# Normalising and turning all node tiles before the one-hot columns, and a new split of the one-hot columns between two engines

**Profiler page.** The page is one execution under the profiler, slowest core; times in us unless marked ns, Lnnn a source line. Parts: engine busy times, 40 slices in busy tenths (PEclk is TensorE's granted clock), DMA queues, the critical chain, the costliest instruction groups (busy, mean ns, idle before and its releaser), DMA issues. The chain is left out here.

```text
span 1825.4 us, 24810 instructions
## 1 busy us (share of the span) xinstructions
PE 1522.9 (83%) x6797; PEld 905.9 (50%) x6847; DVE 1180.6 (65%) x3023; ACT 558.9 (31%) x1605; POOL 670.6 (37%) x824
## 2 busy tenths in 40 slices
PE   1579898999955999999966748989888989679997
PEld 0244476545542444444435635656555656345554
DVE  8669899599560111111116839988888888479895
ACT  3585420011111000000002116666666666311110
POOL 4000000111012566666304357777767776000000
PEclk9999999999957999999997979999999999789999
DMA  8000000321128666666122112111222133200001
GB/s 322 1 1 0 1 1 1 139 64 36 37 74 316 209 224 212 208 209 212 32 80 88 52 58 58 57 56 56 49 52 52 58 50 44 110 9 12 35 23 43
DMA packets 61209, 152.58 MB, mean 84 GB/s; under 512 B 15737, under 2 KB 26992, under 8 KB 60982
## 3 DMA queue, kind: packets, MB, share of 16 engines
q0 software_dynamic: 22960, 58.07, 11.9%
q1 hardware_dynamic: 23718, 71.25, 10.7%
q10 hardware_dynamic: 14432, 22.16, 3.6%
HBM read 116.83 MB, written 34.43 MB: 83 GB/s over the span
## 5 line engine op out<-in xcount | busy, mean ns | idle before, releaser
L1103 PE MATMUL hidden_ps<-ixing_and_expert_weights,token_turned 128*128 x544 | 237.8, 596 | 0.2
L1426 POOL DMA_INDIRECT left_of_edge<-left_rows,gather_index x200 | 192.6, 963 | 86.6 <-issue 47.2
L1062 POOL DMA_INDIRECT edge_rows<-edge_row,source_i x160 | 189.0, 1181 | 48.8 <-issue 48.8
L1529 ACT ACTIVATE edge_value<-left_of_edge,edge_value 128x64 f32<-128x64 f32 x800 | 195.8, 336 | 0.1
L1177 DVE TENSOR_TENSOR expert_hidden<-hidden_ps,expert_bias 128x512 f32<-128x512 f32 x17 | 11.8, 691 | 258.9 <-PE hidden_ps L1103 258.9
L1103 PEld LDWEIGHTS hidden_ps<-ixing_and_expert_weights,token_turned 128*128 128x128 f32 x544 | 102.7, 191 | 123.5 <-issue 123.5
L610 PE MATMUL chunk_fields<-high_one_hot,low_one_hot 125*128 125x440 f32 x320 | 127.8, 558 | 21.2 <-ACT high_one_hot L542 19.6
L901 PE MATMUL node_product<-mix,ixing_and_expert_weights 128*128 128x512 f32 x320 | 138.9, 593 | 1.9 <-PEq L99 1.9
L1461 DVE TENSOR_REDUCE slot_best<-score_spread_ps 128x4 f32<-128x512 f32 x200 | 136.6, 684 | 4.5 <-PE score_spread_ps L1586 4.3
L1432 POOL TENSOR_TENSOR weighted_message<-leaky_message,att_rows 128x1024 f32<-128x1024 f32 x50 | 117.5, 2350 | 16.1 <-DVE leaky_message L1469 14.7
L1601 PE MATMUL message_ps<-left_of_edge,ident 128*128 128x256 f32 x400 | 122.8, 390 | 0.0
(11 more groups left out here) (347 smaller groups left out, 2611.1 us busy)
## 6 DMA issues: line engine op xcount, KB each, us to landing
ixing_and_expert_weights<-in_L_ffn_w SPq DMA_DIRECT2D x8, 4096.0 KB, 16.4
expert_weight<-in_L_ffn_w POOLq DMA_DIRECT2D x8, 2048.0 KB, 8.9
token_rows<-zeros SPq DMA_DIRECT2D x17, 512.0 KB, 7.4
slot_token<-token_rows ACTq DMA_DIRECT2D x17, 512.0 KB, 3.6
expert_rows<-expert_result ACTq DMA_DIRECT2D x17, 512.0 KB, 2.7
x_nodes<-in_x SPq DMA_DIRECT2D x9, 512.0 KB, 8.5
out<-x_nodes SPq DMA_DIRECT2D x9, 512.0 KB
expert_bias<-in_L_ffn_b SPq DMA_DIRECT2D x8, 512.0 KB, 17.4
```

Source lines behind the costliest of these rows:

```text
L1062: pool.indirect_dma_start(out=edge_rows, in_=c.edge_row[:, j, :], in_offset=None, out_offset=bass.IndirectOffsetOnAxis(ap=c.edge_address[: ...
L1103: ins = pe.matmul(hidden_ps[:, j, cols], token_turned[:, j, k, :], weight1[:, buffer, k, cols], start=(k == 0), stop=(k == KT - 1))
L1426: pool.indirect_dma_start(out=left[:, j, k, :], out_offset=None, in_=left_rows, in_offset=bass.IndirectOffsetOnAxis(ap=index[:, j, k:k + 1 ...
L1529: ins = nc.scalar.mul(value[:, j % B2, k, h, 0:HW], left[:, j, k, h * HW:(h + 1) * HW], value[:, j % B2, k, h, HW:HW1])
```

**Timings so far.**

| | us |
|---|---|
| median of 3 runs (1832.16 to 1838.05) | 1832.44 |
| profiled execution, time | 1827.89 |
| profiled execution, span | 1825.4 |
| busy in the span: TensorE / VectorE / ScalarE / GpSimd | 1522.9 / 1180.6 / 558.9 / 670.6 |
| first matmul of a column starts at | 60.26 |
| `low_one_hot` of the last column is begun at | 210.6 |
| ScalarE idle ahead of its first column, from about 37.5 | 18.05 |
| ScalarE idle while it waited for the second tile's power on GpSimd | 9.29 |
| the largest VectorE operations between the columns (L704, L153, L170, L174, L175), together | 12.2 |

**Reference program.**

```python
# x: (1250, 1024); src, dst: (20000,); edge_weight: (20000,)
def _layernorm(x, axis=-1, eps=1e-05):
    m = jnp.mean(x, axis=axis, keepdims=True)
    v = jnp.var(x, axis=axis, keepdims=True)
    return (x - m) / jnp.sqrt(v + eps)

def _L0_gnn_ref(x, nnz_weight, bias, edge_index):
    row, col = (edge_index[0], edge_index[1])
    W = jnp.zeros((OUTDIM, INDIM), dtype=nnz_weight.dtype).at[row, col].add(nnz_weight)
    return x @ W.T + bias

edge_index = jnp.stack([src, dst])
x = x + _L0_gnn_ref(_layernorm(x), edge_weight, L0_gnn_bias, edge_index)
# then: a top-1 mixture of 8 experts, graph attention over 41,250 edges, an FP4-quantised feed-forward
...
```

**Patch.** ScalarE normalises all ten tiles before its first column. TensorE turns tiles 0 and 1, multiplies the class totals, turns tiles 2 to 7, and then takes the columns, with tile 8 turned behind column 3 and tile 9 behind column 7. The matmul that turns the class owners moves from before column 0 to before column 8. The first twelve columns are made by VectorE alone; from column 12 on ScalarE scales two of every three columns (99 of 160) where it scaled every second one (80).

```diff
--- before.py
+++ after.py
@@ -417,7 +417,9 @@
 def prepare(nc, c, raw, edge_rows, token_rows, mixing, spare):
 
     RING = 8
-    LOCAL_FROM, LOCAL_EVERY, EARLY = 4, 8, 2
+    EARLY, BEFORE, ALONE = 2, 8, 12
+    shared_column = [j >= ALONE and j % 3 != 0 for j in range(EJ)]
+    shared_until = [sum(shared_column[:j]) for j in range(EJ + 1)]
     ROWS_AT, SCANS_AT, TOTALS_AT, PLACES_AT, OWNERS_AT = 24, 44, 50, 64, 84
     with ExitStack() as ctx:
         sb, ps, sem = pools(nc, ctx)
@@ -537,7 +539,7 @@
         @block.scalar
         def _(act):
             def scale_column(j):
-                act.wait_ge(plain_hots, j // 2 + 1)
+                act.wait_ge(plain_hots, shared_until[j + 1])
                 nc.scalar.mul(high_hot[:, j % RING, 1, :], high_hot[:, j % RING, 0, :], raw.weight[:, j:j + 1])
                 nc.scalar.mul(high_hot[:, j % RING, 0, :], high_hot[:, j % RING, 0, :], code[:, j:j + 1]).then_inc(scaled, 1)
 
@@ -563,23 +565,15 @@
                     act.wait_ge(turned, 2 * t + half + 1)
                     nc.scalar.copy(mixing[:, t, half * 4:half * 4 + 4, :], turned_ps[:, half, :, :]).then_inc(taken, 1)
 
-            for t in range(EARLY + 1):
+            for t in range(NT):
                 normalise(t)
                 if t >= 1:
                     take_turned(t - 1)
                 finish(t)
-            done = EARLY + 1
+            take_turned(NT - 1)
             for j in range(EJ):
-                if j % 2 == 1:
+                if shared_column[j]:
                     scale_column(j)
-                if j >= LOCAL_FROM and (j - LOCAL_FROM) % LOCAL_EVERY == 0 and done <= NT:
-                    if done < NT:
-                        normalise(done)
-                    take_turned(done - 1)
-                    if done < NT:
-                        finish(done)
-                    done += 1
-            assert done == NT + 1
 
         @block.tensor
         def _(pe):
@@ -597,21 +591,22 @@
             pe.wait_ge(counted, 1)
             pe.matmul(totals_ps[:, 0:CLASSES], c.before[0:EP, :], class_total[:], start=True, stop=True)
             pe.matmul(totals_ps[:, CLASSES:2 * CLASSES], c.ones[0:EP, :], class_total[:], start=True, stop=True).then_inc(class_totals, 1)
-            pe.wait_ge(owners_counted, 1)
-            pe.matmul(owner_ps, pair_owner[0:NPAIR, :], c.ident[0:NPAIR, 0:NPAIR], start=True, stop=True).then_inc(owners_ready, 1)
-            done = EARLY
+            for t in range(EARLY, BEFORE):
+                turn(t)
             for j in range(EJ):
+                if j == RING:
+                    pe.wait_ge(owners_counted, 1)
+                    pe.matmul(owner_ps, pair_owner[0:NPAIR, :], c.ident[0:NPAIR, 0:NPAIR], start=True, stop=True).then_inc(owners_ready, 1)
                 if j == TOTALS_AT:
                     count_totals(nc, pe, c, k, EP, NT)
-                if j % 2 == 1:
-                    pe.wait_ge(scaled, j // 2 + 1)
+                if shared_column[j]:
+                    pe.wait_ge(scaled, shared_until[j + 1])
                 else:
-                    pe.wait_ge(hots, j // 2 + 1)
+                    pe.wait_ge(hots, j + 1 - shared_until[j + 1])
                 pe.matmul(chunk_ps[:, 0:2 * NCHUNK], low_hot[:, j % RING, :], high_hot[:, j % RING, :, :].rearrange("p v n -> p (v n)"),
                           start=(j == 0), stop=(j == EJ - 1)).then_inc(moved, 1)
-                if j >= LOCAL_FROM and (j - LOCAL_FROM) % LOCAL_EVERY == 0 and done < NT:
-                    turn(done)
-                    done += 1
+                if j in (3, RING - 1):
+                    turn(BEFORE + (0 if j == 3 else 1))
 
         @block.vector
         def _(dve):
```

**After the run.** Faster: a run takes 2.2% less time than it did.

The kernel takes 1791.99 us (median of 4 runs, 1790.12 to 1793.74) against 1832.3 us before: the ratio is 0.9775, 95% interval 0.9749 to 0.98, or 40 us less. Forecast were 13 us less.

| stretch (its last mark, before / after) | before, us | after, us | difference |
|---|---|---|---|
| start to the copy-out of the columns (216.5 / 198.1) | 216.5 | 198.1 | -18.4 |
| to the attention stage's first member matrix (1061.7 / 1045.2) | 845.2 | 847.1 | +1.9 |
| attention, to the first turned mean (1588.7 / 1554.1) | 527.0 | 508.9 | -18.1 |
| output and feed-forward, to the end (1825.4 / 1788.3) | 236.7 | 234.2 | -2.5 |

What follows compares the result with a forecast made beforehand. TensorE's columns were taken to bound the first stage. Adding 15 us at the front and 7 us of new waits, less 37 us, gave about -15 us, taken as -13: 1819 us, range 1812 to 1827.

Steps and rivals of the forecast that it cites:

- Later stages follow a common end and should shift along: All stages after the first: they were expected to move earlier with its end, their own times unchanged.
- 15 us more at the front: First stage: column 8 waits for the last early tile, turned near 81 us instead of starting near 66; about 15 us added.
- 37 us less behind it: First stage's columns: 19.6 us of waits, 9 us of turnings and perhaps 8 us of slow matmuls taken away.
- 7 us of new waits: First stage, around columns 50 to 84: VectorE, sorting between columns, falls behind TensorE; 7 us added.
- the way to slower that was named: First stage: late GpSimd powers make tiles take 9 us, column 8 starts 21 us later, about 1840 us; slower 0.07.
- The waits for ScalarE's scaled columns: First stage: TensorE's 19.6 us of waits for scaled columns, held up behind tile work, would be taken away.
- The turnings: First stage: eight of ten turnings lay between columns at 1.2 us each; about 9 us would be taken away.
- The slow matmuls: First stage: some 11 us went into slower column matmuls on TensorE; perhaps 8 us of it would be taken away.

**Why the prediction was wrong: the direction and the first stage were right, half of the gain was outside the sum.**

**The main cause.** The change made the kernel 40 us faster for two unconnected reasons. The first is the one that it was read for: with all node tiles normalised and turned before column 8, TensorE no longer waits for ScalarE between the columns, and the first stage ends 18.4 us earlier (198.1 us instead of 216.5). The second is the place of code: VectorE's program is 18 instructions shorter ahead of the attention loop, and the loop's five returns cost 0.9 us in all instead of 15.4. With what followed from those pauses that makes the attention stage 18.1 us shorter (508.9 us instead of 527.0). Putting 18 idle instructions back into the changed kernel, in a stage where VectorE waits anyway, took the second part back alone: 1810.65 us, first stage 198.1, attention 527.6. Adding 80 idle instructions to the kernel before gave the second part without the first: 1815.53 us, attention 512.2.

**"Later stages follow a common end and should shift along": the step that failed.** The prediction put the change of every later stage at nothing, by an argument from source. The attention stage's source, data and buffers are the same, and its engines start from a common end, but its instructions are fetched, and what a branch back cost depended on where the loop lay. Four places were run, counted from the place before the change. With the loop 18 instructions earlier (the whole change, and the new split alone) or 80 later, the five returns cost 0.9 to 1.2 us in all and the loop took 337.8 to 338.3 us. At the old place (before, and with 18 idle instructions put back) or 6 later (the early tiles alone) they cost 14.9 to 15.4, and the loop took 355.7 to 355.8. That the stage's start doesn't matter is shown by the halves of the change: with the early tiles alone the stage began at 1052.7 us and took 528.1, with the split alone it began at 1068.5 and took 509.8.

The second gain was luck: nothing in the change aimed at it, and another number of shared columns could have missed it, as the early tiles alone did. With the first stage's 18.4 us alone the time would have been about 1814 us, inside the forecast range of 1812 to 1827.

The hint stood in the profile of before. VectorE idled 15.4 us in five pieces ahead of one line with "issue" as the only releaser of these pieces, and the instruction queue carried 63 packets, 23 of them inside the loop between 1210 and 1468 us. In the changed kernel's trace that queue carries none in the same stretch. The Trainium skill, Runtime: NRT & Kernel Launch, section Instruction fetch mechanics, says that a taken branch whose target isn't in the window of code that the engine holds makes it fetch the target by DMA before it can go on; by that rule, the traces agree: 3.1 us a return, with a packet in each of the five pauses, where it fetches, and no packet and 0.2 us where it doesn't. The window's size in pages is the page's figure and was not measured here.

**Why 15 us of pauses became 18 us.** The pauses at the returns fell from 15.4 to 0.9 us, 14.5 us, and the loop from 355.7 to 338.3 us, 17.4 us. So about 3 us more were lost behind the returns, 0.6 us each; the last 0.7 of the stage's 18.1 us lie outside the loop. TensorE was held up with VectorE: inside the loop its matmuls that spread the scores waited for VectorE's maxima (L1461, L1456 after) as follows, before and after (in total, times, longest):

```profile
PE score_spread_ps L1583 <- DVE slot_best L1461: 15.7, 5, 3.4
```

```profile
PE score_spread_ps L1578 <- DVE slot_best L1456: 1.1, 4, 0.3
```

Windows around the first return, before, show the pause and what came behind it:

```profile
1219.00:1225.00 6.00, 4.04 (x41) 2.71 (x39) 2.86 (x13) 2.55 (x8) 4.28 (x6) 1.00 0.16 46
1225.00:1234.00 9.00, 7.06 (x26) 4.40 (x27) 6.32 (x15) 4.51 (x18) 5.06 (x8) 0.62 0.10 30
```

In the 9 us behind the return TensorE's granted clock was 0.62, so for most of them at the lower of its two levels (1.2 instead of 2.4 GHz). Behind the same return of the changed kernel it was 1.00:

```profile
1206.00:1215.00 9.00, 8.38 (x65) 5.47 (x63) 8.06 (x25) 5.92 (x23) 7.17 (x10) 1.00 0.19 58
```

Not every return shows it so plainly. In the 9 us behind the five returns the clock was 0.62, 0.81, 0.64, 0.62 and 0.81 before, and 1.00, 0.81, 0.81, 1.00 and 1.00 after. How much of the 3 us the clock took, and how much the wait itself, was not told apart.

**The first stage, term by term.** Forecast were 15 us more at the front, 37 us less behind it and 7 us of new waits, together -15, taken as -13; -18.4 was measured.
- Column 8 was put at 81 us, and started at 80.22, some 14 us later than the 66 us that the forecast compares it with. A tile costs ScalarE 5.88 us, forecast 6.0. The powers on GpSimd, the way to slower that was named, were not late again: seven more tiles went through at that pace.
- The waits for ScalarE's scaled columns, 19.6 us, went to 0.3.
- The turnings, 1.04 us each, no longer lie between the columns behind column 8: 8.3 us for eight, forecast 9.
- The slow matmuls gave 5.4 us (127.8 to 122.4), not 8. Why is open: one stretch at the lower clock lies at the start of TensorE's long run (granted 0.91 from 80 to 100 us), but with the 18 idle instructions put back that window was granted 1.00, the one from 140 to 160 us 0.91, and the column matmuls were busy 123.6 us.
- The new waits for VectorE were put at 7 us, and column matmuls waited 1.5 us for it, 1.6 before. This is the mis-sized term of the first stage. VectorE works almost without a pause from 100 to 160 us (19.5 to 19.7 of every 20 us), but TensorE keeps 18.9 to 19.9 of 20.

With the waits for both engines together (21.2 to 2.0 us) these terms make 14 - 19.2 - 8.3 - 5.4, about -19 us.

**What each part was worth.** With the early tiles and the old alternation of columns, the first stage ends at 202.8 us; with the new split and the tiles still between the columns, at 218.3; with both, at 198.1; with neither, at 216.5. So the early tiles give 13.7 us alone, and the split 4.7 us more once ScalarE has nothing but columns to do. Beside the tiles the split shows no gain; its 1.8 us of loss lie within the scatter, as the unchanged first stage ended at 219.3 us in the profile of the kernel with 80 instructions added behind it. The run with the early tiles alone also keeps the first twelve columns with VectorE and the later class owners, so these were not told apart.

**Open.** Four places of the loop were tried. How the place decides (which boundary, how far a loop may reach) was not measured; nor were the +1.9 and -2.5 us of the other stretches traced to a cause.

**What to carry to other kernels.**

A stage with the same source need not take the same time after an edit far ahead of it: count the instructions that an edit adds to or takes from an engine whose later loop branches back, and look for idle pieces labelled "issue" at a loop's first line and for instruction packets inside the loop. To tell such a gain from that of the edit itself, put as many idle instructions back where the engine waits anyway, and compare the stages. Where one engine serves both a critical stream and a side job, price the side job ahead of the stream (here some 14 us) against the waits and interruptions that it makes inside it (here some 28 us), and try a shift of work onto that engine afterwards: here it was worth 4.7 us then and nothing visible before.

**What the runs showed of the hardware that had not been expected.**

- The return of one and the same VectorE loop cost 0.3 us or less, or 2.5 to 3.4 us, depending on its place in the program (18 instructions earlier or 80 later against the old place or 6 later). From the first of the costly pauses to the last, 21 packets ran on the instruction queue q14, one of them starting inside each pause, in all three kernels that had them; from the first to the last cheap return there was none on that queue, in the three others.
- A kernel with 80 more VectorE instructions ran 16 us faster than without them (1815.53 against 1831.62 us).
